# Attention output additions and tile statistics of a first-half batch in the other order

### What does this kernel compute?

```python
xn = _layernorm(x)
# attention: xm mixes each token with the one before it
k = exp(min(xm @ Wk.T, 60)); v = xm @ Wv.T; r = xm @ Wr.T
# wkv, sum_k: sums over earlier tokens of k*v and k, decayed per head
rwkv = sigmoid(r) * wkv / sum_k
attn = rwkv @ Wo.T
# feed-forward
xf = (xn - mean(xn)) * rsqrt(var(xn) + 1e-3) * ln_gamma + ln_beta
beta = mean(abs(W)); w_q = clip(round(W / (beta + 1e-5)), -1, 1)
gamma = max(abs(xf))                     # over all batches
xq = clip(xf * 128 / gamma, -128 + 1e-5, 128 - 1e-5)
out = x + attn + (xq @ w_q) * (gamma * beta / 128)
```

### What does the change do?

In the first half, VectorE's additions of both attentions are put ahead of the statistics that stood before them: those of `other1` in the middle of a batch (4 times) and those of the next batch's `other0`, with the running maximum, at its end (3 times; the last batch of the half has none there). The second half runs the same instructions as before.

```diff
                             if c == CH:
                                 rwkv(b, c - 1)
                                 rwkv_lo(b, c - 1)
+                                add_out(b, ph, "attn0")
                                 if ph == "A":
                                     tile_stats(b, ph, "other1", is_last)
-                                add_out(b, ph, "attn0")
...
-                if ph == "A" and not last_a:
-                    tile_stats(b + 1, ph, "other0", is_last)
-                    largest(b)
                 if last_a:
                     ternary_sum()
                     quantise()
                     scales()
                 add_out(b, ph, "attn1")
+                if ph == "A" and not last_a:
+                    tile_stats(b + 1, ph, "other0", is_last)
+                    largest(b)
```

### What did one profiled run look like?

The page is one execution under the profiler, slowest core; times in us unless marked ns, Lnnn a source line. Parts: engine busy times, 40 slices in busy tenths (PEclk is TensorE's granted clock), DMA queues, the critical chain, the costliest instruction groups (busy, mean ns, idle before and its releaser), DMA issues.

```text
span 902.7 us, 12790 instructions
## 1 busy us (share of the span) xinstructions
PE 875.9 (97%) x3984; PEld 715.6 (79%) x3984; DVE 768.4 (85%) x1282; ACT 509.3 (56%) x830; POOL 207.3 (23%) x242
## 2 busy tenths in 40 slices
PE   3989999999999999999999999999999999999998
PEld 2778878788777877788888888888888888888886
DVE  6998998989898988989897897878878878789684
ACT  4584757657574757657554554554636536355441
POOL 5552334143252334140020120110201103012000
PEclk9899999999999999999999999999999999999999
DMA  8222415042422415045442345234441542334211
GB/s 279 106 82 84 150 39 194 13 152 71 151 81 76 157 46 186 12 151 167 160 153 100 121 152 186 77 121 139 147 146 70 171 139 94 134 110 140 94 48 46
DMA packets 59841, 107.13 MB, mean 119 GB/s; under 512 B 7712, under 2 KB 7712, under 8 KB 59808
## 3 DMA queue, kind: packets, MB, share of 16 engines
q1 hardware_dynamic: 59808, 106.73, 35.0%
HBM read 64.76 MB, written 41.96 MB: 118 GB/s over the span
## 4 chain that ended last, share of the span: by engine, by line
PE 69%; DVE 17%; issue 6%; ACT 4%; DMA 3%; POOL 0%; DVEq 0%; SPq 0%; ACTq 0%; POOLq 0%
PE kvr L504 13%; PE kvr L506 13%; PE kvr L505 13%; PE out_banks L543 6%; PE out_banks L545 6%; PE out_banks L525 5%; PE out_banks L522 5%; PE out_banks L524 5%; DVE scans L966 3%; DVE bn_stats L829 3%; DMA ffn_input<-evacuated 2%; DVE k_and_kv L956 1%; DVE evacuated L885 1%; PE transposed L457 1%; DVE absmax L892 1%
## 5 line engine op out<-in xcount | busy, mean ns | idle before, releaser
L1235 POOL TENSOR_TENSOR evacuated<-normed,mix_over_ffn_row 128x512 f32<-128x512 f32 x28 | 51.3, 1831 | 339.1 <-DVE ffn_lo L909 339.1
L504 PE MATMUL kvr<-xm_hi,wk_hi 128*128 128x512 f32 x256 | 104.1, 407 | 4.0 <-DVE xm_lo L909 4.0
L504 PE MATMUL kvr<-xm_hi,wv_hi 128*128 128x512 f32 x256 | 103.5, 404 | 1.5 <-DVE wv_lo L914 1.3
L504 PE MATMUL kvr<-xm_hi,wr_hi 128*128 128x512 f32 x256 | 103.5, 404 | 0.0
L522 PE MATMUL out_banks<-wo_hi,rwkv_hi 128*128 128x512 f32 x256 | 101.5, 397 | 0.0
L525 PE MATMUL out_banks<-wo_hi,rwkv_lo 128*128 128x512 f32 x256 | 101.3, 396 | 0.0
L524 PE MATMUL out_banks<-wo_lo,rwkv_hi 128*128 128x512 f32 x256 | 101.2, 395 | 0.0
L506 PE MATMUL kvr<-xm_hi,wk_lo 128*128 128x512 f32 x256 | 100.8, 394 | 0.0
L506 PE MATMUL kvr<-xm_hi,wr_lo 128*128 128x512 f32 x256 | 100.6, 393 | 0.0
L506 PE MATMUL kvr<-xm_hi,wv_lo 128*128 128x512 f32 x256 | 100.6, 393 | 0.0
L505 PE MATMUL kvr<-xm_lo,wk_hi 128*128 128x512 f32 x256 | 100.4, 392 | 0.0
(11 more groups left out here) (133 smaller groups left out, 1931.4 us busy)
## 6 DMA issues: line engine op xcount, KB each, us to landing
other<-ffn_input SPq DMA_DIRECT2D x64, 256.0 KB, 5.4
x<-in_x SPq DMA_DIRECT2D x15, 1024.0 KB, 5.8
other<-in_x SPq DMA_DIRECT2D x8, 1024.0 KB, 5.9
ffn_input<-evacuated SPq DMA_DIRECT2D x32, 256.0 KB, 4.7
ffn_input<-parked SPq DMA_DIRECT2D x32, 256.0 KB, 2.2
attn_scratch<-x SPq DMA_DIRECT2D x8, 1024.0 KB, 4.4
parked<-attn_scratch SPq DMA_DIRECT2D x8, 1024.0 KB, 7.3
out<-parked SPq DMA_DIRECT2D x8, 1024.0 KB, 5.2
```

The costliest lines, as they stand in the source:

```text
L504: nc.tensor.matmul(KVR[:, m, :], hi, XH[t][:, ch, :], start=(ch == 0), stop=False)
L1235: G.tensor_tensor(U[:, n % RING, :], XN[:, ch, :], BC[:, :], ALU.mult).then_inc(pool_v, 1)
```

### What were the times without the change?

| what | before |
|---|---|
| device time, median of 3 runs | 905.37 us (903.38 to 907.18) |
| profiled execution: time, span | 904.54 us, 902.7 us |
| TensorE matmuls busy | 875.9 us (97%) |
| VectorE busy | 768.4 us (85%) |
| ScalarE busy | 509.3 us (56%) |
| GpSimd busy | 207.3 us (23%) |
| first half, 131 to 233 us: TensorE, VectorE busy | 100.43 us, 91.57 us of 102 us |

### Faster or slower?

The kernel needs nearly the same time, 0.19% less.

The changed kernel takes 903.0 us (median of 22 runs, 901.18 to 904.51) against 904.34 us for the kernel before (902.89 to 907.18). The ratio, which is that of all runs and not of the two medians, is 0.9981, with a 95% interval of 0.9974 to 0.9989: 1.7 us less, between 1.0 and 2.4 us. The predicted step was 2.2 us. The profiled execution of after has a span of 901.1 us.

What follows compares the result with a forecast made beforehand. The prediction took TensorE, nearly always at work in the first half, as the bound, so only its waits count. From 905.4 us it took off 2.2 us at three batch ends, nothing for the middles: 903.2 us, range 901.2 to 905.6 us.

Steps and rivals of the forecast that it cites:

- The transposes no longer wait: 3 x 0.75 = 2.2 us.: At three batch ends: with additions first, TensorE's transposes into the last output bank stop waiting, taking 2.2 us off the path.
- The statistics there slip by some 2.5 us, which nothing needs so soon.: At the batch ends: VectorE's statistics of the next batch start some 2.5 us later, at no cost.
- 1.7 us of slack are left, and this is off the path.: Middle of each batch: GpSimd's normalising ends near 191.0 us, ahead of transposes at 192.67 us, so the swap costs nothing.
- strongest way to the other side: Middle of four batches: GpSimd some 2.6 us longer beside VectorE's scans, TensorE waits 3.6 us in all; kernel 906.8 us.

### Why the time came out near the prediction, and where the reasoning failed

**The outcome.** The kernel takes 1.7 us less, 903.0 us, where 2.2 us less was predicted. That the sum came close is luck in part, as two errors have opposite signs: the swap at the batch ends is worth some 3.2 us by the trace, not 2.2 us (3.3 us by the times, between 2.1 and 4.5 us), and the swap in the middle of the batches costs part of it, where it was taken to be free. The predicted 903.2 us also started from 905.4 us, the median of three runs, where that of all 22 is 904.34 us.

In what follows a slot is four transposes on TensorE, one slot ahead of each group of projection matmuls, numbered from 0 in each batch; an undisturbed step from slot to slot is 3.2 us.

**The main cause: at three batch ends VectorE's additions end 3.1 to 3.2 us earlier against slot 0 (in the traces, at the second of them, 230.39 us instead of 233.50 us).** With that swap alone the kernel took 901.18 us against 905.02 us, ratio 0.9963 (0.9950 to 0.9977). The earlier additions let go two things at once, and the first brings nothing without the second:

- TensorE's transposes into the fourth output bank (slot 1). They had a wait, and it went: the predicted mechanism.
- SyncE's queue. It waits for the additions, stores the tile of x, loads the next tile into its place, and only then stores the next batch's first feed-forward input. Before, that store ended at 244.62 us, and the buffer that it sets free is the one that ScalarE needs for slot 4, on which the next tile's statistics and the transposes of slot 8 follow. This path was as long as TensorE's own, and the prediction did not have it.

Two runs without the swap and one with it show this. With slot 1's transposes put behind their projection group, so that they no longer wait, and nothing else changed, the kernel stayed as it was (ratio 1.0002): TensorE won 0.98 us by slot 2 and lost 0.96 us at slot 8, behind ScalarE's wait of 0.95 us for the store. With that and the store of slot 0 issued ahead of the wait for the additions, the ratio was 0.9963, the whole gain of the end swap. With the end swap, but the store of x held back until the statistics were done, the ratio was 1.0000 and slot 8 waited 1.2 us. The store alone early, with the wait of slot 1 left, was not run; the trace of before leaves little to win by it, as ScalarE was busy until 244.60 us and the store had ended at 244.62 us. The page of before had the sign of it, in its chain of the work that ended last, by engine and line:

```profile
PE 69%; DVE 17%; issue 6%; ACT 4%; DMA 3%; POOL 0%; DVEq 0%; SPq 0%; ACTq 0%; POOLq 0%
PE kvr L504 13%; PE kvr L506 13%; PE kvr L505 13%; PE out_banks L543 6%; PE out_banks L545 6%; PE out_banks L525 5%; PE out_banks L522 5%; PE out_banks L524 5%; DVE scans L966 3%; DVE bn_stats L829 3%; DMA ffn_input<-evacuated 2%; DVE k_and_kv L956 1%; DVE evacuated L885 1%; PE transposed L457 1%; DVE absmax L892 1%
```

and the same lines of the page of after:

```profile
PE 80%; DVE 10%; issue 4%; ACT 2%; POOL 1%; DMA 1%; SPq 0%; DVEq 0%; POOLq 0%; ACTq 0%
PE kvr L504 15%; PE kvr L506 15%; PE kvr L505 15%; PE out_banks L545 6%; PE out_banks L543 6%; PE out_banks L525 6%; PE out_banks L524 6%; PE out_banks L522 6%; DVE bn_stats L829 2%; PE transposed L457 2%; PE out_banks L457 1%; DVE x L1004 1%; DVE scans L966 1%; DMA parked<-in_weights 1%; DVE xm_lo L909 1%
```

`DMA ffn_input<-evacuated` is 2% of the chain before and is no longer among the lines listed after, while TensorE's share grew from 69% to 80%.

**"The transposes no longer wait: 3 x 0.75 = 2.2 us."** This is the gain forecast for the batch ends, where slot 1 waited for the additions, three times 0.75 us by the profile's list of waits. The place was right, the size too small, and the second follower of the additions, SyncE's queue, was not in it. The listed wait of 0.75 us leaves out what the modelled ends of the matmuls cover. From slot 0 to slot 1 TensorE took 4.12, 4.09 and 4.11 us at the three ends, and 3.19 to 3.20 us after: 2.7 us. Slot 1 to 2 brings 0.04 to 0.07 us more at each end, and the step to slot 8 shrinks by 0.14, 0.15 and 0.07 us, together some 3.2 us, close to the time that the end swap alone measured. It could be kept only because the store came earlier too.

**"The statistics there slip by some 2.5 us, which nothing needs so soon."** This held at the batch ends: the statistics start at 230.31 us instead of 228.05 us, and no wait of TensorE came of it.

**"1.7 us of slack are left, and this is off the path."** This step, on the middle of the batches, failed. The prediction had GpSimd's normalising end near 191.0 us, ahead of the transposes of slot 16 at 192.67 us. The statistics did slip by 4 us, as forecast. But GpSimd's normalising of two chunks, moved by that beside VectorE's scans, took 3.20 us instead of 1.55 us and ended at 192.61 us, which used up the slack. The steps from slot 15 to 16 and 16 to 17 grew by 0.54, 0.30, 0.29 and 0.26 us in the four batches, 1.4 us in all. The prediction had named just this as its strongest way to the other side, and priced it at 3.6 us: GpSimd's work some 2.6 us longer and 0.9 us of wait in each batch. In the second batch the traces have it 1.9 us longer from the first of GpSimd's small operations to the end of the normalising (5.78 us against 3.89 us). With GpSimd normalising one chunk instead of two the wait at slot 16 was gone (3.21 us), which shows that it was GpSimd's; the time did not get better (ratio 0.9989), since ScalarE's added chunk passed the delay on to slot 20.

The sum by these steps is 3.2 - 1.4 = 1.8 us, inside the measured 1.0 to 2.4 us. The middle's 1.4 us is read from the trace; the middle swap alone measured a ratio of 1.0006 (0.9997 to 1.0015), where by its trace the middles cost 1.1 us and the waits at the batch ends, which were still there, absorbed 0.4 us of it.

Why GpSimd takes twice as long is not shown by a run of its own. In the middle of before VectorE mostly stands idle or reduces one operand while GpSimd normalises. After, it runs a scan and then the multiplication and addition of L973, which reads two tiles of SBUF and itself takes 1.62 us instead of 1.29 us. The trace of before already had this price, once in each batch, where GpSimd normalises a tile of x beside the same instructions:

```profile
201.75 3.58 POOL L1162 TENSOR_SCALAR normed<-x,own_stats 128x512 f32<-128x512 f32 x2 [0.37 <-POOL own_stats L1145]
...
202.53 1.62 DVE L973 SCALAR_TENSOR_TENSOR k_and_kv<-k_and_kv,constants,scans 128x1024 f32<-128x1024 f32 x1
```

In the first half of before L973 took 1.62 or 1.63 us in just the four places where it ran wholly beside such a normalising, which took 3.58 to 3.70 us there, and 1.28 or 1.29 us in the other 28. So the 1.55 us that the prediction carried over was the price beside a nearly idle VectorE. The Trainium skill, in "SBUF — State Buffer", section "Who interferes with whom", says that VectorE's instructions with two inputs in SBUF contend with GpSimd's reads, for a port that both share. These numbers agree with it, in that both engines' instructions stretch where they overlap; the share of each instruction was not separated.

### What carries over to other kernels?

An operation that ends earlier is worth what all its followers make of it: list every engine and DMA queue that waits for it, the queue's later work behind that wait too, before pricing the one wait that the profile prints. On an engine with modelled ends measure waits as the step between the starts of like instructions against the undisturbed step. And when work moves to another place in an engine's order, ask what it will now run beside: slack counted in the old durations may not be there, and the trace of before may show the new ones at another place.

### What was not expected of the hardware?

- GpSimd's normalising of two chunks of 128x512 took 1.54 us beside an idle or reducing VectorE and 3.20 us beside its scans and the multiplication and addition of two tiles behind them, with the latter stretched from 1.29 to 1.62 us.
- A 256 KB store issued right behind a 1024 KB load took 6.40 us to land. Issued some 7 us ahead of its old place (1.5 us instead of 8.8 us behind the start of slot 0), with no load ahead of it, it took 2.0 us; together with a later slot 1 this was worth 3.3 us of the kernel without any engine doing less.
